# Attention heads of an adaLN block: the softmax sums' reciprocal moved from VectorE to GpSimd, and the turned rows copied through a staging buffer

## The chip, the cores and the metric

One core of one Trainium2 chip runs the whole program. The metric is the device time of one execution in microseconds (us). A "step" below is the work on four attention heads (one of sixteen such groups).

## The reference, cut to what matters

An adaLN block: a layer norm with modulation, an attention with 16 heads of width 8 over 4 sequences of 512 tokens, then a second modulated layer norm and an expert-choice feed-forward with 8 experts. Only the attention's end matters here:

```python
attn = jnp.einsum('bhqd,bhkd->bhqk', query, key) / scale
attn = jax.nn.softmax(attn, axis=-1)
out = jnp.einsum('bhqk,bhkd->bhqd', attn, value)
out = out.transpose(0, 2, 1, 3).reshape(b, s, d_model)
return out @ Wo_w + Wo_b
```

## The kernel before, in words

All buffers, waits and the order of each engine's instructions are written out by hand. The attention runs in 16 steps, s = 0 to 15 (`q` the sequence, `r` the group in it, `u = s % 2` the buffer). Steps 0 to 3 and 14, 15 are written out on most engines; those between run in hardware loops of two or four steps. In step s the engines work on several heads' groups at once:

- TensorE, in one fixed order: eight `max_unit`s of step s+2 (scores in bf16 parts, L1295), each into a pair of PSUM banks, for the row maxima; sixteen `exp_unit`s of step s (scores minus maximum, L1318), numbered n = 0 to 15; the products of exponentials and values (`weigh`, L1332), whose values carry a column of ones so that the softmax sum comes out as row HD; and `out_turn(s - 2)` (L1347), four transposes of the finished output `osb` into bank 2 or 0. In the middle of a step the order is: `exp_unit` 8, `weigh(…, 3)`, `out_turn`, `exp_unit` 9, `max_unit` 5, `exp_unit` 10 and 11, `max_unit` 6, `exp_unit` 12, `weigh(s, u, 0)`.
- VectorE: eight reductions of 1024 columns (`maxima`, L892). Between the fifth and sixth of them stands `copied(s - 2)` (L862): reciprocal of the turned sums (L867), copy of the turned rows into `An` (L870). `s_no` counts the copies. The transposes and `max_unit` 6 use the same pair of banks, so `max_unit` 6 waits for `s_no`.
- ScalarE: sixteen exponentials (L711), one copy of the output (`out_copy`, L698, ahead of exponential 9) and one of the turned maxima (L691).
- GpSimd, in the queue's order: `values` (L433, the values plus bias into `VA`), `max_parts` (L443 to L450, the maxima of a later step split into three bf16 parts), `scaled` (L463, the rows in `An` times the reciprocals in `rs`). Ahead of its loop it also makes the gates and adds a bias to `X` (L519), which stands between `scaled(0)` and `scaled(1)`; after `scaled(1)` come `values(4)` and `max_parts(5)`.
- SyncE issues the DMAs: keys and queries of a later step (L293), then six small ones that bring the parts of the maximum into `QB` (`load_max`, L301). `exp_unit` 0 of a step waits for those.

`exp_unit` n waits until ScalarE has read the bank that it writes; for n from 6 on that is written as a list, and the wait counts exponentials within the step:

```python
EXP_HELD = [-2, -1, 1, None, 3, 2] + [n - 2 for n in range(6, 2 * 2 * TC)]
...
pe.wait_ge(s_ex, 16 * s + EXP_HELD[n])
```

So `exp_unit` 12 waits until exponentials 0 to 9 of its step are done, and `weigh(s, u, 0)` behind it waits for the same count. `copied` serves steps' outputs 0 to 11; outputs 12 to 15 are divided on VectorE itself (`normed` and the code behind it).

Of the kernel before, what the change touches and what calls it, by code (L numbers as in the profile page):

```python
# [14 lines left out]
NH, HD = 16, 8  # L15
DC = 64
TC = L // 128
NS = NB * NH // 4
# [28 lines left out]
def build(nc, t, out):  # L47
    fp32, bf16, fp16, i32 = mybir.dt.float32, mybir.dt.bfloat16, mybir.dt.float16, mybir.dt.int32
    ACT = mybir.ActivationFunctionType
    ALU = mybir.AluOpType  # L50
    AX = mybir.AxisListType
    ds = bass.ds
# [6 lines left out]
    with ctx:  # L59
        def sb(name, shape, dt=fp32):  # L60
            return ctx.enter_context(nc.sbuf_tensor(name, shape, dt))

        def sem(name):
            return ctx.enter_context(nc.semaphore(name))
# [43 lines left out]
        VA = sb("VA", [128, 2, TC, 4, 32])  # L108
        osb = sb("osb", [128, 2, L])
        rs = sb("rs", [128, 2, 16])  # L110
        An = sb("An", [128, NB, TC, 4, 32])

        def carve():
# [22 lines left out]
        def flat(buf, letters):  # L136
# [57 lines left out]
        s_held = sem("s_held")  # L194
# [11 lines left out]
        l_e = [sem(f"l_e{r}") for r in range(4)]  # L206
        s_mx, s_mxd, s_mt, s_mn, s_pp, s_parts = (
            sem(n) for n in ("s_mx", "s_mxd", "s_mt", "s_mn", "s_pp", "s_parts"))
        s_sc, s_ex, s_va, s_pv, s_oe, s_ot, s_rs, s_no, s_an = (
            sem(n) for n in ("s_sc", "s_ex", "s_va", "s_pv", "s_oe", "s_ot", "s_rs", "s_no", "s_an"))  # L210
        s_prep, s_gp, s_xb = sem("s_prep"), sem("s_gp"), sem("s_xb")

        s_aT, s_aTe, s_y, s_x2 = (sem(n) for n in ("s_aT", "s_aTe", "s_y", "s_x2"))
# [159 lines left out]
        def _(pool):  # L373

            for s_ in (s_kt, s_qt, s_kf, s_u, s_qad, s_qf, s_ot, s_an, s_an):
                pool.sem_inc(s_, 1)
            nc.gpsimd.memset(ones[:], 1.0).then_inc(s_ones, 1)  # L377
            nc.gpsimd.memset(mhalf[:], -0.5).then_inc(s_const, 1)
            nc.gpsimd.memset(KB[:].rearrange("p r i t -> p (r i t)").bitcast(fp32), ONE_PAIR).then_inc(s_one, 1)
            nc.gpsimd.memset(VA[:], 0.0).then_inc(s_prep, 1)  # L380
# [72 lines left out]
            def an_place(s):  # L453
                if isinstance(s, int):
                    return An[:, s // 4, :, s % 4, :]
                return An[:, ds(s // 4, 1), :, ds(s % 4, 1), :].rearrange("p a q g c -> p (a q g) c")

            def scaled(s, u):

                pool.wait_ge(s_no, s + 1)  # L460
                pool.sem_inc(s_held, 1)
                a = an_place(s).rearrange("p q (j d) -> p q j d", d=HD)
                nc.gpsimd.tensor_tensor(  # L463
                    a, a, rs[:, u, :].rearrange("p (q j) -> p q j", j=4).unsqueeze(3).to_broadcast([128, TC, 4, HD]),
                    ALU.mult).then_inc(s_an, 1)

            gate_rows = modrow[:, :, :].rearrange("p b (j c) -> p b j c", c=D)[:, :, 0:4:3, :]
# [20 lines left out]
            def gates_use(n):  # L488
# [24 lines left out]
            values(3, 1)  # L513
            max_parts(4, 0)
            scaled(0, 0)

            pool.wait_ge(s_gate, 2)
            xv = X[:, :, :].rearrange("p (b c) d -> p b c d", b=NB)
            nc.gpsimd.tensor_tensor(xv, xv, bo_g[:].unsqueeze(2).to_broadcast([128, NB, TC, D]),  # L519
                                    ALU.add).then_inc(s_xb, 1)  # L520
            scaled(1, 1)
            with pool.Fori(2, NS // 2 - 1) as it:
                values(it * 2, 0)
                max_parts(it * 2 + 1, 1)
                scaled(it * 2 - 2, 0)
                values(it * 2 + 1, 1)
                max_parts(it * 2 + 2, 0)
                scaled(it * 2 - 1, 1)
# [249 lines left out]
        def _(dve):  # L778
# [83 lines left out]
            def copied(s, u):  # L862

                dve.wait_ge(s_ot, s + 2)
                dve.wait_ge(s_an, s + 1)
                o = ps[:, TURN_BANKS[u], :].rearrange("p (a d) -> p a d", d=32)
                nc.vector.reciprocal(rs[:, u, :].unsqueeze(2), o[:, :, HD:HD + 1]).then_inc(s_rs, 1)  # L867
                dst = (An[:, s // 4, :, s % 4, :] if isinstance(s, int) else
                       An[:, ds(s // 4, 1), :, ds(s % 4, 1), :].rearrange("p a q g c -> p (a q g) c"))
                nc.vector.tensor_copy(dst.rearrange("p q (j d) -> p q j d", d=HD),  # L870
                                      o.rearrange("p (q j) d -> p q j d", j=4)[:, :, :, 0:HD]).then_inc(s_no, 1)

            def normed(s):

                u = s % 2
                dve.wait_ge(s_ot, s + 2)
                dve.wait_ge(s_an, min(s + 1, 14))
                o = ps[:, LAST_TURN, :].rearrange("p (a d) -> p a d", d=32)
                nc.vector.reciprocal(rs[:, u, :].unsqueeze(2), o[:, :, HD:HD + 1]).then_inc(s_rs, 1)
                dve.wait_ge(s_rs, s + 1)  # L880
                nc.vector.tensor_tensor(
                    An[:, 3, :, s % 4, :].rearrange("p q (j d) -> p q j d", d=HD),
                    o.rearrange("p (q j) d -> p q j d", j=4)[:, :, :, 0:HD],
                    rs[:, u, :].rearrange("p (q j) -> p q j", j=4).unsqueeze(3).to_broadcast([128, TC, 4, HD]),
                    ALU.mult).then_inc(s_no, 1)
# [10 lines left out]
            def step(s, u, prev=True, more_max=True):  # L896
                for n in range(8):
                    if n == TURN_AT and prev:
                        copied(s - 2, u)
                    if more_max:  # L900
                        maxima(s + 2, u, n)
# [69 lines left out]
            a_out(2)  # L971
            residual(1)
            normed(12)
            normed_2(0)
            residual(2)
            normed_2(1)
            h2_out(0)
            normed_2(2)
            h2_out(1)
            normed(13)  # L980
            normed(14)
            h2_out(2)
            for h in range(2):
                cols = slice(8 * h, 8 * h + 8)
                dve.wait_ge(s_ot, NS + 1 + h)
                o = ps[:, LAST_O[h], 0:L // 2].rearrange("p (a d) -> p a d", d=32)
                nc.vector.reciprocal(rs[:, 1, cols].unsqueeze(2), o[:, :, HD:HD + 1]).then_inc(s_rs, 1)
                dve.wait_ge(s_rs, NS + h)
                nc.vector.tensor_tensor(
                    An[:, 3, 2 * h:2 * h + 2, 3, :].rearrange("p q (j d) -> p q j d", d=HD),  # L990
                    o.rearrange("p (q j) d -> p q j d", j=4)[:, :, :, 0:HD],
                    rs[:, 1, cols].rearrange("p (q j) -> p q j", j=4).unsqueeze(3).to_broadcast([128, 2, 4, HD]),
                    ALU.mult).then_inc(s_no, 1)
# [23 lines left out]
            for c in range(TC):  # L1017
                n = 3 * TC + c
# [713 lines left out]
```

## Time and profile before

| | |
|---|---|
| Median of 3 runs | 420.15 us (416.94 to 422.37) |
| Profiled execution, whole time | 417.25 us |
| Its span, first to last instruction | 415.5 us |
| Mean granted TensorE clock | 0.877 of full |
| TensorE / VectorE / ScalarE / GpSimd busy | 77% / 66% / 48% / 44% of the span |

The whole time holds 1.75 us more than the span, ahead of the first instruction and behind the last. All positions in the profile are microseconds from the span's start. The attention's steps stand at 66 to 239 us.

### The profile page before, as it was taken

How to read it: one execution, taken by the hardware profiler on the slowest of the kernel's cores; microseconds unless marked ns; L12 is line 12 of the kernel's file. 1: busy time of each engine (PE TensorE's matmuls, PEld its weight loads, DVE VectorE, ACT ScalarE, POOL GpSimd, SP SyncE). 2: the span in 40 equal slices, each digit the busy share in tenths (PEclk: the TensorE clock that was granted, in tenths of full speed). 3: DMA queues.
4: the chain of work that ended last, by engine and by line, in shares of the span. 5: the costliest groups of instructions: out<-in, count | busy, mean ns of one | idle time of the engine just before them, and what ended most of it. 6: DMA issues, size and time to landing. Idle time of an engine off the chain costs nothing.

```text
span 415.5 us, 7084 instructions
## 1 busy us (share of the span) xinstructions
PE 320.2 (77%) x2184; PEld 148.2 (36%) x2184; DVE 272.2 (66%) x545; ACT 201.4 (48%) x390; POOL 184.7 (44%) x216
## 2 busy tenths in 40 slices
PE   8899887999999999999999873112849799671930
PEld 6444542322223222222244252001426565541530
DVE  4589896899999999999967657776512232220210
ACT  1564523898888888888877611000303233220200
POOL 4367715377522222222222712000636887788662
PEclk9899897999999999999999995555759899995785
DMA  8345641011111111111006005100123555554331
GB/s 236 100 149 187 222 163 41 25 46 43 37 40 41 44 40 37 43 40 42 3 2 180 1 27 152 57 0 0 37 68 105 103 124 116 144 103 55 27 28 18
DMA packets 34488, 30.39 MB, mean 73 GB/s; under 512 B 5280, under 2 KB 28704, under 8 KB 34464
## 3 DMA queue, kind: packets, MB, share of 16 engines
q1 hardware_dynamic: 28320, 23.65, 18.3%
q0 software_dynamic: 6144, 6.43, 9.1%
q8 instruction: 14, 0.23, 0.2%
q14 instruction: 10, 0.08, 0.1%
HBM read 18.27 MB, written 11.60 MB: 72 GB/s over the span
## 4 chain that ended last, share of the span: by engine, by line
PE 48%; DVE 24%; POOL 11%; issue 10%; DMA 2%; ACT 2%; DVEq 0%; SPq 0%; POOLq 0%
PE ps L1332 13%; PE ps L1318 9%; POOL out L579 7%; PE ps L1295 7%; DVE mx L892 7%; PE ps L1617 5%; PE ps L1646 3%; DVE big L1040 3%; POOL ex L568 2%; PE ps L1188 2%; PE ps L1628 1%; DVE KB L928 1%; PE ps L1347 1%; DVE big L1139 1%; PE ps L1305 1%
## 5 line engine op out<-in xcount | busy, mean ns | idle before, releaser
L892 DVE TENSOR_REDUCE mx<-ps 128x2 f32<-128x1024 f32 x128 | 150.3, 1220 | 9.5 <-PE ps L1295 7.2
L711 ACT ACTIVATE big<-ps 128x512 f32<-128x512 f32 x256 | 135.8, 599 | 26.0 <-PE ps L1318 24.7
L1332 PE MATMUL ps<-big,VA 128*32 128x256 f32 (+1 forms) x744 | 74.3, 471 | 0.1
L1318 PE MATMUL ps<-QB,KB 51*128 51x512 bf16 x256 | 73.0, 388 | 1.3 <-ACT big L711 1.3
L1295 PE MATMUL ps<-KB,QB 48*128 48x512 bf16 x256 | 60.8, 391 | 3.9 <-ACT modrow L608 1.9
L568 POOL DMA_INDIRECT ex<-rows,idx x32 | 34.1, 1064 | 56.4 <-DVE idx L1144 40.5
L579 POOL DMA_INDIRECT out<-big,idx x32 | 50.6, 1580 | 14.0 <-issue 8.8
L768 ACT ACTIVATE big<-ps,b1c 128x512 f32<-128x512 f32 x32 | 21.8, 687 | 65.0 <-PE ps L1617 60.8
L1617 PE MATMUL ps<-big,w1s 128*128 128x512 f32 x64 | 35.5, 672 | 5.9 <-ACT big L768 4.7
L1318 PEld LDWEIGHTS ps<-QB,KB 51*128 51x128 bf16 x256 | 19.2, 94 | 47.4 <-ACT big L711 34.7
L1646 PEld LDWEIGHTS ps<-w2s,big 128*128 128x128 f32 x256 | 31.1, 200 | 6.9 <-issue 5.2
L1646 PE MATMUL ps<-w2s,big 128*128 128x128 f32 x256 | 31.6, 284 | 0.9 <-ACT big L768 0.9
L1155 DVE TENSOR_TENSOR big<-ps,b2r 128x256 f32<-128x256 f32 x16 | 6.8, 423 | 37.9 <-PE ps L1646 28.5
L443 POOL CAST mxp<-mxn 16x128 bf16<-16x128 f32 x16 | 4.5, 280 | 60.7 <-PE ps L1318 30.7
L1332 PEld LDWEIGHTS ps<-big,VA 128*32 128x32 f32 x744 | 14.6, 108 | 29.1 <-issue 18.8
L759 ACT ACTIVATE big<-ps 16x64 f32<-16x64 f32 (+1 forms) x2 | 0.5, 266 | 47.8 <-PE ps L1628 47.8
L463 POOL TENSOR_TENSOR An<-An,rs 128x128 f32 (+1 forms) x12 | 4.9, 405 | 40.5 <-DVE An L870 40.5
L1110 DVE COPY big<-ps 128x512 f32<-128x512 f32 x8 | 5.5, 691 | 25.2 <-PE ps L1606 18.9
L1591 PE MATMUL ps<-big,same_e 128*128 128x3 f16 x15 | 2.8, 187 | 24.6 <-DVE big L1040 24.6
L1295 PEld LDWEIGHTS ps<-KB,QB 48*128 48x128 bf16 x256 | 12.8, 93 | 24.8 <-DVE mx L892 11.1
L1188 PE MATMUL ps<-ones 128*128 128x256 bf16 x100 | 17.5, 331 | 1.7 <-POOL ones L377 1.7
L1617 PEld LDWEIGHTS ps<-big,w1s 128*128 128x128 f32 x64 | 11.8, 211 | 17.8 <-issue 9.2
(197 smaller groups left out, 421.4 us busy)
## 6 DMA issues: line engine op xcount, KB each, us to landing
KB<-k_parts SPq DMA_DIRECT2D x32, 96.0 KB
QB<-q_parts SPq DMA_DIRECT2D x32, 96.0 KB
w1s<-in_w SPq DMA_DIRECT2D x8, 256.0 KB
w2s<-in_w SPq DMA_DIRECT2D x8, 256.0 KB
k_parts<-big SPq DMA_DIRECT2D x4, 384.0 KB, 3.2
q_parts<-big SPq DMA_DIRECT2D x4, 384.0 KB, 4.8
QB<-mxp SPq DMA_DIRECT2D x96, 2.0 KB
rows<-rw SPq DMA_DIRECT2D x1, 1088.0 KB, 6.0
```

What stands on the lines that cost most here:

```text
L568: pool.indirect_dma_start(out=ex[:, e % 2, c, :], out_offset=None, in_=rows_dram, in_offset=bass.IndirectOffsetOnAxis(ap=idx[:, e, c:c + 1 ...
L579: pool.indirect_dma_start(out=out_rows, out_offset=bass.IndirectOffsetOnAxis(ap=idx[:, e, c:c + 1], axis=0), in_=ys[:, e % 2, c, :], in_of ...
L711: nc.scalar.activation(PT[:, u, 2 * i + half, kc, :], ps[:, EXP_BANKS[n], :], ACT.Exp, scale=SCALE).then_inc(s_ex, 1)
L768: nc.scalar.activation(hid[:, u, f, :], ps[:, 1 + f, :], ACT.Gelu, bias=bias).then_inc(s_gelu, 1)
L892: nc.vector.tensor_reduce(mx[:, u, :].rearrange("p (h a) -> p h a", h=2)[:, :, n], ps[:, max_bank(s, u, n):max_bank(s, u, n) + 2, :], AX.X ...
L1040: ins = nc.vector.tensor_scalar(ge3[:, j, :], sv, now[:, j:j + 1].bitcast(fp32), None, ALU.is_ge, ALU.add, accum_out=cnt3[:, j:j + 1])
L1188: mm(ps[:, bank, 0:256], warm_x[:, 0:128], warm_x, start=True, stop=True)
L1295: ins = mm(ps[:, max_bank(s, u, n) + half, :], QB[rows, r, i, qc * 128:(qc + 1) * 128], KB[rows, r, i, :], start=True, stop=True)
L1318: mm(ps[:, EXP_BANKS[n], :], KB[rows, r, i, kc * 128:(kc + 1) * 128], QB[rows, r, i, :], start=True, stop=True).then_inc(s_sc, 1)
L1332: ins = mm(ps[32 * j:32 * j + 32, 6, cols], VA[:, u, kc, j, :], PT[:, u, j, kc, cols], start=kc == 0 and not cols.start, stop=kc == TC - 1 ...
L1617: mm(ps[:, 1 + f, :], w1s[:, u, f * 128:(f + 1) * 128], exT[:, u, :], start=True, stop=True).then_inc(s_up, 1)
L1646: ins = mm(ps[:, 5 + h, at * 128:(at + 1) * 128], hid[:, u, f, c * 128:(c + 1) * 128], w2s[:, u, f, :], start=f == 0, stop=f == FC - 1)
```

## The change

`copied` no longer takes the reciprocal and no longer writes `An`. It makes one copy of rows and sums, nine columns for each of sixteen (query tile, head) pairs, into a new buffer `turned` of two halves. `scaled` on GpSimd then takes the reciprocal itself, as the sums to the power of a constant -1 (`mone`, filled at the program's start), waits for that by a new semaphore `s_inv`, and multiplies `turned` with it into `An`. The waits on `s_rs` in the two places that still take the reciprocal on VectorE count from another start.

```diff
+        turned = sb("turned", [128, 2, 16, HD + 1])
+        mone = sb("mone", [128, 16])
...
             nc.gpsimd.memset(ones[:], 1.0).then_inc(s_ones, 1)
+            nc.gpsimd.memset(mone[:], -1.0)
...
                 pool.wait_ge(s_no, s + 1)
                 pool.sem_inc(s_held, 1)
-                a = an_place(s).rearrange("p q (j d) -> p q j d", d=HD)
+                nc.gpsimd.tensor_tensor(rs[:, u, :], turned[:, u, :, HD], mone[:], ALU.pow).then_inc(s_inv, 1)
+                pool.wait_ge(s_inv, s + 1)
+                pool.sem_inc(s_held, 1)
                 nc.gpsimd.tensor_tensor(
-                    a, a, rs[:, u, :].rearrange("p (q j) -> p q j", j=4).unsqueeze(3).to_broadcast([128, TC, 4, HD]),
+                    an_place(s).rearrange("p q (j d) -> p q j d", d=HD),
+                    turned[:, u, :, 0:HD].rearrange("p (q j) d -> p q j d", j=4),
+                    rs[:, u, :].rearrange("p (q j) -> p q j", j=4).unsqueeze(3).to_broadcast([128, TC, 4, HD]),
                     ALU.mult).then_inc(s_an, 1)
...
                 o = ps[:, TURN_BANKS[u], :].rearrange("p (a d) -> p a d", d=32)
-                nc.vector.reciprocal(rs[:, u, :].unsqueeze(2), o[:, :, HD:HD + 1]).then_inc(s_rs, 1)
-                dst = (An[:, s // 4, :, s % 4, :] if isinstance(s, int) else
-                       An[:, ds(s // 4, 1), :, ds(s % 4, 1), :].rearrange("p a q g c -> p (a q g) c"))
-                nc.vector.tensor_copy(dst.rearrange("p q (j d) -> p q j d", d=HD),
-                                      o.rearrange("p (q j) d -> p q j d", j=4)[:, :, :, 0:HD]).then_inc(s_no, 1)
+                nc.vector.tensor_copy(turned[:, u], o[:, :, 0:HD + 1]).then_inc(s_no, 1)
...
-                dve.wait_ge(s_rs, s + 1)
+                dve.wait_ge(s_rs, s - 11)
...
-                dve.wait_ge(s_rs, NS + h)
+                dve.wait_ge(s_rs, 4 + h)
```

## Rows read from the trace of the kernel before

**Rows 1.** The page's head: busy time of the engines

```profile
PE 320.2 (77%) x2184; PEld 148.2 (36%) x2184; DVE 272.2 (66%) x545; ACT 201.4 (48%) x390; POOL 184.7 (44%) x216
```

**Rows 2.** Busy time in the stretch of steps 4 to 13 (PE, PEld, DVE, ACT, POOL)

```profile
105.45:207.90 102.45, 101.63 (x853) 30.86 (x850) 98.48 (x101) 91.53 (x181) 24.94 (x61) 1.00 0.11 37
```

**Rows 3.** VectorE's groups in that stretch: busy us, mean ns, idle before

```profile
L892 DVE TENSOR_REDUCE mx<-ps 128x2 f32<-128x1024 f32 x81 | 95.1, 1220 | 1.8
L870 DVE COPY An<-ps 128x128 f32 x10 | 2.9, 291 | 1.5 <-issue 0.8
L867 DVE RECIPROCAL rs<-ps 128x16 f32<-128x16 f32 x10 | 2.6, 257 | 0.6
```

**Rows 4.** Chain that ended last, step 10's middle: start, us, what

```profile
178.02 0.30 DVE An L870
...
178.37 0.39 PE ps L1295 x2
```

**Rows 5.** Timeline, step 10: reciprocal, exp_unit 10 and 11, copy, weights and matmul of exp_unit 12

```profile
177.61 0.26 DVE L867 RECIPROCAL rs<-ps 128x16 f32<-128x16 f32 x1
...
177.78 0.45 PE L1318 MATMUL ps<-QB,KB 51*128 51x512 bf16 x2
...
178.02 0.29 DVE L870 COPY An<-ps 128x128 f32 x1 [0.16 <-issue]
...
178.49 0.09 PEld L1318 LDWEIGHTS ps<-QB,KB 51*128 51x128 bf16 x1
178.60 0.38 PE L1318 MATMUL ps<-QB,KB 51*128 51x512 bf16 x1
```

**Rows 6.** Timeline, step 10: exponential 9 on ScalarE

```profile
177.84 0.60 ACT L711 ACTIVATE big<-ps 128x512 f32<-128x512 f32 x1 [0.28 <-PE ps L1318]
```

**Rows 7.** Timeline, step 11, the same places, and max_unit 6 (L1295)

```profile
187.82 0.26 DVE L867 RECIPROCAL rs<-ps 128x16 f32<-128x16 f32 x1
...
188.08 0.45 PE L1318 MATMUL ps<-QB,KB 51*128 51x512 bf16 x2
...
188.22 0.29 DVE L870 COPY An<-ps 128x128 f32 x1
...
188.57 0.39 PE L1295 MATMUL ps<-KB,QB 48*128 48x512 bf16 x2
188.78 0.09 PEld L1318 LDWEIGHTS ps<-QB,KB 51*128 51x128 bf16 x1
```

**Rows 8.** GpSimd instructions by line: duration ns min/median/max (power, product)

```profile
L387 POOL TENSOR_TENSOR rstd<-var,mhalf x4: 1006/1010/1045, 7.1 to 13.8; 128x4 f32<-128x4 f32 x4
L390 POOL TENSOR_TENSOR nmr<-negm,rstd x3: 198/198/216, 12.0 to 14.9; 128x4 f32<-128x4 f32 x3
```

**Rows 9.** GpSimd's timeline ahead of its loop: behind scaled(0), to max_parts(5)

```profile
103.36 4.53 POOL L519 TENSOR_TENSOR X<-X,bo_g 128x2048 f32<-128x2048 f32 x1
107.86 0.40 POOL L463 TENSOR_TENSOR An<-An,rs 128x128 f32<-128x128 f32 x1
108.22 0.44 POOL L433 TENSOR_TENSOR VA<-Vall,bv_row 128x128 f32 x1
111.51 0.28 POOL L443 CAST mxp<-mxn 16x128 bf16<-16x128 f32 x1 [2.84 <-ACT mxn L691]
...
112.45 0.28 POOL L448 CAST mxp<-mxr 16x128 bf16<-16x128 f32 x1 [0.17 <-POOL mxr L445]
112.81 0.42 POOL L450 TENSOR_TENSOR mxp<-mxr,mxp 16x128 bf16<-16x128 f32 x1
```

**Rows 10.** SyncE's timeline: load_max(5), issue of six DMAs

```profile
113.37 4.14 SPq L301 DMA_DIRECT2D QB<-mxp  x6
```

**Rows 11.** DMA engines' busy share from 117.5 to 119.9 us, 40 slices of 0.06 us

```profile
DMA  1000000000010000000000000000000000000000
```

**Rows 12.** TensorE's weight load of exp_unit 0 at the start of step 5

```profile
119.54 0.10 PEld L1318 LDWEIGHTS ps<-QB,KB 51*128 51x128 bf16 x1
```

**Rows 13.** GpSimd's timeline in a step of the loop: scaled, values, max_parts

```profile
189.02 0.40 POOL L463 TENSOR_TENSOR An<-An,rs 128x128 f32 x1 [3.99 <-DVE An L870]
189.80 0.46 POOL L433 TENSOR_TENSOR VA<-Vall,bv_row 128x128 f32 x1 [0.38 <-issue]
193.50 0.28 POOL L443 CAST mxp<-mxn 16x128 bf16<-16x128 f32 x1 [3.24 <-PE ps L1318]
```

More of the change, by code:

```diff
@@ L208, in build @@
             sem(n) for n in ("s_mx", "s_mxd", "s_mt", "s_mn", "s_pp", "s_parts"))
-        s_sc, s_ex, s_va, s_pv, s_oe, s_ot, s_rs, s_no, s_an = (
-            sem(n) for n in ("s_sc", "s_ex", "s_va", "s_pv", "s_oe", "s_ot", "s_rs", "s_no", "s_an"))
+        s_sc, s_ex, s_va, s_pv, s_oe, s_ot, s_rs, s_no, s_an, s_inv = (
+            sem(n) for n in ("s_sc", "s_ex", "s_va", "s_pv", "s_oe", "s_ot", "s_rs", "s_no", "s_an", "s_inv"))
         s_prep, s_gp, s_xb = sem("s_prep"), sem("s_gp"), sem("s_xb")
```

## The prediction

> **What bounds the kernel now.** I began with the page's head: TensorE is busy 77% of the span and VectorE 66%, which says little, because the stages differ [rows 1]. The busy time of the stretch of steps 4 to 13, where ten of the twelve changed copies lie, says more: TensorE is occupied for 101.63 of 102.45 us at full clock, VectorE for 98.48, ScalarE for 91.53 and GpSimd for only 24.94 [rows 2]. So VectorE looks nearly full, and an edit that takes an instruction off it looks like a gain. The groups of VectorE show what is to be had: the reciprocal is 0.257 us, the copy 0.291 us, and almost nothing is idle [rows 3].
>
> Then I read the chain that ended last inside one step. It goes through TensorE nearly everywhere, and passes over the edited place: the copy, then max_unit 6 (L1295) right behind it [rows 4]. The edit lies on the path, with a price that depends on what else max_unit 6 and the instructions behind it wait for. That is in the timeline, read instruction by instruction in two neighbouring steps [rows 5 to 7].
>
> **VectorE's side, the gain.** In step 10 the reciprocal started at 177.61 and the copy at 178.02, 0.41 later, since register work stood between them; the copy ended at 178.31, and max_unit 6 began at 178.37, 0.06 behind it [rows 4, 5]. The new copy can start where the reciprocal did. It moves 144 columns for 128: between 0.291 (nothing for the columns) and 0.291 x 144/128 = 0.327 us; I take 0.31, the middle. It ends at 177.92, 0.39 earlier, and max_unit 6 is released at 177.98.
>
> How much of that does TensorE keep? In step 11 exp_unit 10 and 11 run from 188.08 to 188.53; one such matmul takes 0.38, so exp_unit 11 began at 188.15, and as 512 columns at 2.4 GHz (the clock granted in this stretch, at 1.00 [rows 2]) are 0.21 us, max_unit 6 could have begun at 188.36. It began at 188.57 [rows 7]: held for 0.2 us. In step 10 the same working gives 178.23 - 0.38 + 0.21 = 178.06 against 178.37 [rows 5], held for 0.3. If nothing else held the queue, twelve copies would win 6 x (0.2 + 0.3) = 3.0 us.
>
> But the next instruction is exp_unit 12, which by its list waits for exponential 9. That one runs on ScalarE from 177.84, released by exp_unit 9, to 178.44 [rows 6], and exp_unit 12 loads its weights at 178.49, 0.05 behind it, though its matmul starts only at 178.60 because max_unit 6 came late [rows 5]. Exponential 9 doesn't move: exp_unit 9 stands ahead of all that is edited. So exp_unit 12 can win only 178.60 - 178.49 = 0.11 us in step 10. In step 11 the load is at 188.78 and the matmul follows it at once, so it wins 0.01 [rows 7]. The instruction behind it, weigh, waits for the same count, and the order is fixed, so this is what the step wins. **A wait for ScalarE takes the place of the one for VectorE.** Sum: 6 x 0.11 + 6 x 0.01 = 0.7 us. What is late next on VectorE is the sixth reduction, held by max_unit 5 instead of by the copy; it stays off the path.
>
> **GpSimd's side, the cost.** Each step adds a power of 128x16 and a wait on its result. The trace has no power of that size. Four columns take 1.01 us (1.045 at most), while a product of four columns takes 0.198 [rows 8]. Lower bound: 1.01, if the cost is all per instruction. Upper bound: 4 x 1.045 = 4.18. If the part above a product's goes by columns, it is 0.20 + 16 x (1.01 - 0.20)/4 = 3.44 us. I take 3.44: the product's own row shows that a call costs 0.2 and not 1.0, so 0.8 us is the arithmetic of four columns. The Trainium skill, "GPSIMD Engine Reference", section 2.1, describes an elementwise instruction there as a software loop whose bound is the number of elements behind a short dispatch; by that rule too the sum would be 3.44, and no row of this trace has a second width to show it.
>
> Queued behind the power are the product, values and max_parts, and for max_parts wait SyncE's six small DMAs and exp_unit 0 of a later step. In the loop the cover is wide: GpSimd is idle 3.24 us ahead of max_parts, whose start is set elsewhere [rows 13]. In step 11 the copy now ends at 187.82 + 0.31 = 188.13 [rows 7]. The product starts at 188.13 + 0.17 for the wait (as the 0.17 of L448 [rows 9]) + 3.44 + 0.51 for the second wait and the address (what lay between the old copy's end at 188.51 and the product at 189.02 [rows 7, 13]) = 192.25, that is 3.23 later than 189.02. Cost: nothing, up to a power of 3.5 us; beyond that the DMAs' own slack covers 1.3 us more (next paragraph), so up to 4.8 us.
>
> Ahead of the loop the cover is thinner, because scaled(0) and scaled(1) both stand ahead of max_parts(5) with the 4.53 us addition to X between them, and the queue is filled from 103.0 to 108.67, followed by 2.84 us of idling [rows 9]. Two powers, each with 0.17 for its wait, bring 2 x 3.61 = 7.2 us; 2.84 are absorbed and max_parts(5) is 4.4 late. Its end at 113.23 is followed by the six issues, 113.37 to 117.51 [rows 9, 10]; their last packets run at about 118.2 [rows 11], and exp_unit 0 of step 5 loads weights at 119.54 [rows 12]: 1.3 us of slack. **TensorE stalls once, at the start of step 5, for 4.4 - 1.3 = 3.1 us.** By the bounds: 0 for 1.01 us (2 x 1.18 < 2.84), and 8.7 - 4.1 = 4.6 for 4.18. The stall begins once the power exceeds (2.84 + 1.3)/2 - 0.17 = 1.9 us. values(4), also later by 7.2, ends near 115.9, ahead of the product of step 4 at about 117.
>
> The filling of mone costs a memset while GpSimd waits for the first statistics: nothing. The changed counts of s_rs cost nothing: the reciprocals of outputs 0 to 11 no longer count.
>
> **Sum.** 417.25 - 0.7 + 3.1 = 419.6 us for the profiled execution. That stands 2.9 below the median of the runs; against the median it is 420.15 + 2.4 = 422.5 us.
>
> **The rivals.**
> 1. The power is short (1.01 to about 1.9 us). No stall; 420.15 - 0.7 = 419.4. For: the arithmetic may be piped over columns. Against: the 0.2 us product. The Trainium skill's same page, section 4.1, calls GpSimd about 2 times slower than VectorE on two-input elementwise work. As a mechanism of this kernel, twice the reciprocal's 0.257 is 0.51 us, which gives the same 419.4; by that rule the trace disagrees, as four columns already take 1.01.
> 2. ScalarE doesn't hold exp_unit 12, and TensorE keeps all of the earlier copy: 420.15 - 3.0 = 417.2 with a short power, 420.3 with a long one. Against: the weight load 0.05 behind exponential 9 [rows 5, 6].
> 3. Slower: the power is so long that max_parts is late in every step of the loop. It decides from 4.8 us. At 5.5 us ten steps lose 0.7 each, step 5's start 11.3 - 4.1 = 7.2, less the 0.7 won: 420.15 + 13.5 = 433.7. For: the sums are read 36 bytes apart, of which no power row exists. Against: it is above four times the four-column price.
>
> **How the numbers follow.** Forecast (a power of 2.6 to 4.2 us) 0.50; rival 1, with the powers up to 2.6, 0.30; rival 2 0.08; rival 3 0.08; something not thought of 0.04. The forecast's own range is 420.9 to 424.1. The range must reach rival 1 at 419.4, and the runs shown scatter by 2 to 3 us: 417.8 to 425.2. It leaves out most of rivals 2 and 3. A change of 2% (8.4 us) is about what a measurement of this kernel can tell from none; only rival 3 and half of the unforeseen go beyond it: faster 0.02, within 0.90, slower 0.08.
>
> **What the profile after would show.** The copy at about 0.31 us starting where the reciprocal did; exp_unit 12's matmul right behind its weight load in every step, 0.05 behind exponential 9; pairs of steps 0.12 shorter than before; a power of about 3.4 us on GpSimd; max_parts(5) near 116 and a gap on TensorE at the start of step 5. I am wrong if the power's price doesn't go by columns, or if steps shorten by 0.2 or more each.

## The result and the profile after

The changed kernel took 424.46 us (median of 26 runs, 419.62 to 430.83), the kernel before 419.75 us (26 runs, 415.53 to 424.86). The ratio is 1.0104, with a 95% interval of 1.0074 to 1.0134: slower by 4.4 us, within 3.1 to 5.6. The forecast was 2.4 us slower, which lies below that interval. The prediction's whole range (417.8 to 425.2) held the time, the forecast's own (420.9 to 424.1) did not. The ratio compares the fast executions of both kernels while the medians are of all, and the profiled execution of the changed kernel is a slow one (427.52 us, 3.1 above its median), so what it shows behind the attention is not taken for the change.

First the small part that came as forecast. The timeline of the changed kernel's step 10, from exp_unit 9 to exp_unit 12 (start, us, engine, line, tile, shape, count, and in brackets the idle time and who ended it):

```profile
184.06 0.39 PE L1321 MATMUL ps<-QB,KB 51*128 51x512 bf16 x1
...
184.25 0.31 DVE L874 COPY turned<-ps 128x144 f32<-128x144 f32 x1
...
184.43 0.46 PE L1321 MATMUL ps<-QB,KB 51*128 51x512 bf16 x2
184.49 1.09 ACT L718 ACTIVATE big<-ps 128x512 f32<-128x512 f32 x2 [0.28 <-PE ps L1321]
...
184.65 0.46 PE L1298 MATMUL ps<-KB,QB 48*128 48x512 bf16 x2
...
184.74 2.91 POOL L465 TENSOR_TENSOR rs<-turned,mone 128x16 f32<-128x16 f32 x1 [3.37 <-DVE turned L874]
185.13 0.09 PEld L1321 LDWEIGHTS ps<-QB,KB 51*128 51x128 bf16 x1 [0.42 <-ACT big L718]
185.14 0.39 PE L1321 MATMUL ps<-QB,KB 51*128 51x512 bf16 x1
```

The lines moved by a few: L1321 is the old L1318 (exp_unit), L1298 the old L1295 (max_unit), L874 the one copy, L718 the exponentials (9 and 10 stand in one line, x2). The copy takes 0.31 us and max_unit 6 now begins 0.22 us after exp_unit 10, where it began 0.59 and 0.49 after it in [rows 4, 5] and [rows 7]. Yet exp_unit 12 loads its weights only at 185.13, with 0.42 idle, released by "ACT big L718": exponential 9 began at 184.49, and at 0.60 each [rows 6] it ended at 185.09. Before, max_unit 6 held the matmul of exp_unit 12 longer than its weights did, by 0.11 in step 10 and by 0.01 to 0.02 in step 11 [rows 5, 7].

Now the loss. GpSimd ahead of its loop, to be laid beside [rows 9]:

```profile
103.09 2.92 POOL L465 TENSOR_TENSOR rs<-turned,mone 128x16 f32<-128x16 f32 x1
106.19 0.41 POOL L468 TENSOR_TENSOR An<-turned,rs 128x128 f32<-128x128 f32 x1 [0.18 <-POOL rs L465]
106.56 4.55 POOL L526 TENSOR_TENSOR X<-X,bo_g 128x2048 f32<-128x2048 f32 x1
111.05 2.93 POOL L465 TENSOR_TENSOR rs<-turned,mone 128x16 f32<-128x16 f32 x1
114.16 0.41 POOL L468 TENSOR_TENSOR An<-turned,rs 128x128 f32<-128x128 f32 x1 [0.18 <-POOL rs L465]
114.83 0.46 POOL L436 TENSOR_TENSOR VA<-Vall,bv_row 128x128 f32 x1 [0.26 <-issue]
115.23 0.28 POOL L446 CAST mxp<-mxn 16x128 bf16<-16x128 f32 x1
...
116.53 0.41 POOL L453 TENSOR_TENSOR mxp<-mxr,mxp 16x128 bf16<-16x128 f32 x1
```

The 2.84 us of idling ahead of max_parts(5) are gone, and it ends at 116.94 instead of 113.23. What hangs on it is in the chain that ended last (start, us, what):

```profile
116.53 0.42 POOL mxp L453
...
116.98 0.70 SPq L303
...
120.48 1.69 DMA QB<-mxp
122.18 0.12 issue
122.30 0.76 PE ps L1321 x2
```

and in TensorE's timeline, where the weights of [rows 12] had been loaded at 119.54:

```profile
119.53 0.60 PE L1298 MATMUL ps<-KB,QB 48*128 48x512 bf16 x2
122.30 0.76 PE L1321 MATMUL ps<-QB,KB 51*128 51x512 bf16 x2 [2.18 <-DMA QB<-mxp]
```

exp_unit 0 of step 5 starts at 122.30. It and the next matmul take 0.76 us together; two such took 0.45 in [rows 5]. That slowness is the part which I had not forecast, and the busy times of the stretches around it show it (us, then busy of PE, PEld, DVE, ACT, POOL; behind them the granted clock of TensorE, DMA share, GB/s). To be compared with [rows 2], where the clock is 1.00 throughout:

```profile
105.45:119.00 13.55, 13.48 (x113) 4.11 (x115) 12.84 (x13) 11.91 (x24) 12.60 (x11) 1.00 0.10 31
119.00:122.30 3.30, 1.12 (x13) 0.22 (x12) 2.38 (x3) 1.52 (x3) 1.68 (x3) 1.00 0.02 3
122.30:132.70 10.40, 10.40 (x52) 2.26 (x53) 4.81 (x4) 5.30 (x11) 1.39 (x4) 0.51 0.12 41
132.70:214.00 81.30, 81.03 (x680) 24.40 (x678) 77.15 (x72) 72.95 (x144) 41.39 (x56) 1.00 0.11 36
```

TensorE sits idle for 2.18 us, and directly behind that its clock is granted at 0.51, the lower of its two levels (1.2 GHz), for 10.4 us. In that stretch VectorE and ScalarE are busy for half as long as usual: everything runs at TensorE's pace.

The lengths of the steps, from the start of exp_unit 0 of one to that of the next, put prices on both (all read off the timelines; "sum" is steps 1 to 13):

| kernel | steps 2, 3 | step 4 | step 5 | steps 6 to 12 | sum |
|---|---|---|---|---|---|
| before | 10.32, 10.20 | 10.30 | 10.20 | 10.29, 10.20 by turns | 132.64 |
| after | 10.20, 10.20 | 12.75 | 14.50 | 10.20 | 138.87 |

So in the steps of this execution: 0.6 us won by shorter steps, 2.55 lost by the wait, 4.3 by the half clock, 6.2 lost in all. That is more than the 4.4 us that the runs show as the usual loss; **after_again** below says why.

### The profile page after: what moved, and what is told of

Its sections match the earlier page's. It is cut to its first block, busy times and chain, and to the rows that moved or that the text cites. A ratio compares the mean times of both kernels' runs of the same rounds, so it can differ in the third digit from the quotient of the medians.

```text
span 425.7 us, 7073 instructions
## 1 busy us (share of the span) xinstructions
PE 327.9 (77%) x2184; PEld 150.3 (35%) x2184; DVE 271.0 (64%) x533; ACT 201.8 (47%) x390; POOL 219.9 (52%) x229
## 4 chain that ended last, share of the span: by engine, by line
PE 45%; DVE 20%; POOL 18%; issue 9%; DMA 4%; ACT 1%; SPq 1%; DVEq 0%; POOLq 0%
PE ps L1335 13%; PE ps L1321 10%; POOL out L586 10%; PE ps L1298 6%; POOL ex L575 4%; DVE mx L895 3%; DVE big L1043 3%; PE ps L1620 2%; PE ps L1191 2%; PE ps L1350 2%; DMA out<-big,idx 2%; PE ps L1631 1%; POOL rs L465 1%; DVE KB L931 1%; POOL X L526 1%
## 5 line engine op out<-in xcount | busy, mean ns | idle before, releaser
L718 ACT ACTIVATE big<-ps 128x512 f32<-128x512 f32 x256 | 135.9, 598 | 32.1 <-PE ps L1321 30.9
L1335 PE MATMUL ps<-big,VA 128*32 128x256 f32 (+1 forms) x744 | 78.3, 494 | 0.1
L1321 PE MATMUL ps<-QB,KB 51*128 51x512 bf16 x256 | 75.1, 399 | 3.9 <-DMA QB<-mxp 2.2
L1298 PE MATMUL ps<-KB,QB 48*128 48x512 bf16 x256 | 62.8, 397 | 2.9 <-ACT modrow L615 1.9
L465 POOL TENSOR_TENSOR rs<-turned,mone 128x16 f32<-128x16 f32 x12 | 35.0, 2915 | 33.7 <-DVE turned L874 33.7
L1321 PEld LDWEIGHTS ps<-QB,KB 51*128 51x128 bf16 x256 | 19.3, 95 | 56.7 <-ACT big L718 41.2
L1298 PEld LDWEIGHTS ps<-KB,QB 48*128 48x128 bf16 x256 | 13.1, 94 | 20.0 <-DVE mx L895 10.3
```

Of the source, the lines that this page charges most:

```text
L465: nc.gpsimd.tensor_tensor(rs[:, u, :], turned[:, u, :, HD], mone[:], ALU.pow).then_inc(s_inv, 1)
L718: nc.scalar.activation(PT[:, u, 2 * i + half, kc, :], ps[:, EXP_BANKS[n], :], ACT.Exp, scale=SCALE).then_inc(s_ex, 1)
L1298: ins = mm(ps[:, max_bank(s, u, n) + half, :], QB[rows, r, i, qc * 128:(qc + 1) * 128], KB[rows, r, i, :], start=True, stop=True)
L1321: mm(ps[:, EXP_BANKS[n], :], KB[rows, r, i, kc * 128:(kc + 1) * 128], QB[rows, r, i, :], start=True, stop=True).then_inc(s_sc, 1)
L1335: ins = mm(ps[32 * j:32 * j + 32, 6, cols], VA[:, u, kc, j, :], PT[:, u, j, kc, cols], start=kc == 0 and not cols.start, stop=kc == TC - 1 ...
```

## The experiments

**late_add**: the changed kernel without the wait.

```diff
-            pool.wait_ge(s_gate, 2)
-            nc.gpsimd.tensor_tensor(xv, xv, bo_g..., ALU.add).then_inc(s_xb, 1)
             scaled(1, 1)
-            with pool.Fori(2, NS // 2 - 1) as it:
+            values(4, 0)
+            max_parts(5, 1)
+            pool.wait_ge(s_gate, 2)
+            nc.gpsimd.tensor_tensor(xv, xv, bo_g..., ALU.add).then_inc(s_xb, 1)
+            scaled(2, 0)
+            values(5, 1)
+            max_parts(6, 0)
+            scaled(3, 1)
+            with pool.Fori(3, NS // 2 - 1) as it:
```

> The changed kernel with the 4.5 us addition to X moved from between scaled(0) and scaled(1) to behind max_parts(5), the first turn of GpSimd's loop being written out for it. Theory A (the cost of the change is the one late max_parts(5), through TensorE's wait at the start of step 5 and the half clock that follows it): steps 4 and 5 both take 10.20 us like the others, the clock stays whole from step 3 to step 13, and the time is 0.7 us below before (about 419.0, ratio 0.998). Theory B (the power also costs in the loop, or later, in a way the steps do not show): the stall goes but 1 us or more of the loss stays, 420.7 or above.

Measured: ratio to before 0.9996 (0.9947 to 1.0045), steps 2 to 12 all 10.20 us (sum 132.03), and the clock whole in the stretch of [rows 2]. GpSimd is busy for 57.27 us there and not 24.94, and nothing is late:

```profile
105.45:207.90 102.45, 102.12 (x858) 31.32 (x854) 97.81 (x91) 92.01 (x182) 57.27 (x73) 1.00 0.12 37
```

```profile
110.29 0.46 POOL L436 TENSOR_TENSOR VA<-Vall,bv_row 128x128 f32<-128x128 f32 x1
111.87 0.28 POOL L446 CAST mxp<-mxn 16x128 bf16<-16x128 f32 x1 [1.12 <-issue]
...
113.56 4.52 POOL L529 TENSOR_TENSOR X<-X,bo_g 128x2048 f32<-128x2048 f32 x1
```

The stretch and the steps are theory A. The loss is gone from the time too: the changed kernel's interval (1.0074 to 1.0134) lies wholly above this one. But the time can't tell 0.6 us won from nothing, and its interval reaches past 420.7 us, where theory B begins, so against a smaller cost elsewhere only the steps speak.

**late_add_before**: the same move in the kernel before, the counterpart.

> The kernel before with nothing but the late addition to X (the move that rids the changed kernel of its wait). By theory A there was no wait to be rid of: steps 10.20 and 10.30 as before, ratio 1.000, so the 1% between the changed kernel and the one with the late addition is the removed wait and not a gain of the move. By theory B the move is worth something by itself: ratio 0.997 or less.

Measured: ratio 1.0014 (0.9969 to 1.0059), steps 10.30 and 10.20 by turns, sum 132.62. The move by itself is worth nothing.

**two_powers**: the cost without the change.

```diff
             def scaled(s, u):
                 pool.wait_ge(s_no, s + 1)
                 pool.sem_inc(s_held, 1)
+                if isinstance(s, int):      # s = 0 and 1 only
+                    nc.gpsimd.tensor_tensor(spare[:], rs[:, u, :], mone[:], ALU.pow).then_inc(s_inv, 1)
+                    pool.wait_ge(s_inv, s + 1)
```

> The kernel before, with reciprocal and copy on VectorE as they were, and one power of 128x16 into a spare buffer, with a wait, put ahead of scaled(0) and of scaled(1) only. Theory A (the whole loss comes from these two): steps keep 10.20 and 10.30 us by turns, step 4 takes about 12.8, step 5 about 14.5, and the time is 0.7 above the changed kernel, ratio to before about 1.015. Theory B (the loss comes from the powers of all steps, or from the staging copy): ratio under 1.005.

Measured: ratio 1.0126 (1.0059 to 1.0193); steps 2 to 5 take 10.32, 10.20, 12.53 and 14.50, those behind them 10.29 and 10.20 by turns, sum 139.16. Two powers outside the loop make the whole loss, the half clock with it; the stretch shown lies in step 5, which began at 125.62:

```profile
126.30:136.50 10.20, 10.20 (x54) 2.38 (x48) 4.88 (x5) 5.44 (x11) 1.39 (x4) 0.50 0.13 41
```

**busy_wait**: the wait without the idleness.

```diff
-            with pe.Fori(1, NB - 1) as q:
+            for q in range(1, NB - 1):
                 for r in range(4):
-                    step(q, r)
+                    step(q, r, busy=22 if (q, r) == (1, 1) else 0)
...
                 max_of(0)
+                if busy:
+                    pe.wait_ge(s_ex, 16 * s + EXP_HELD[0])
+                    stay_warm(busy, EXP_BANKS[0])
                 exp_unit(q, r, 0)
```

> The changed kernel with 22 spare matmuls of 256 columns (22 x 0.107 = 2.35 us) put ahead of exp_unit 0 of step 5, where TensorE otherwise waits for the DMAs, and with the loop over sequences 1 and 2 written out on TensorE for that. Theory A (idleness of about 2.5 us takes the clock down for the next 10.2 us, and that costs 4.3 us beside the 2.55 of the wait): step 4 keeps its 12.75 us, step 5 goes from 14.5 back to 10.2, the time is 4.3 below the changed kernel. Theory B (the clock falls for a reason of its own, or step 5 is slow because VectorE and GpSimd have to catch up): step 5 stays above 12 us.

Measured: ratio to before 1.0066 (1.0027 to 1.0106), against 1.0104 (1.0074 to 1.0134) for the changed kernel. That is 1.6 us less by the middle values, with intervals that overlap, and not the 4.3 less that theory A named: the time does not prove the clock's part, and speaks against one as large as 4.3. The steps do show it. Step 4 took 13.02 and step 5 9.97, 22.99 together, where the changed kernel has 27.25; sum 134.63. The sum of the two steps is theory A's to 0.1 us, and the spare matmuls stand where the idleness was, with the clock of the ten microseconds around and behind them:

```profile
123.53 2.58 PE L1191 MATMUL ps<-ones 128*128 128x256 bf16 x22
```

```profile
122.00:132.00 10.00, 10.00 (x90) 4.21 (x87) 7.19 (x7) 6.79 (x14) 3.54 (x7) 1.00 0.13 42
```

It stays at 1.00 although exp_unit 0 comes as late as in the changed kernel. TensorE's loop written out leaves the other steps at 10.20, so it has no part in that. The 22 matmuls took 2.58 us and not 2.35, so step 4 is longer by 0.27 and step 5 begins with less left to catch up.

**after_again**: the changed kernel, unaltered, once more.

> The changed kernel once more, unaltered, for one more look at steps 4 and 5. If the half clock always follows the wait, step 4 is 12.75 and step 5 is 14.5 us, as in the profile at hand. If it depends on where the clock's periods fall in an execution, step 5 is between 10.2 and 14.5, and the measured loss of 4.4 us is a mean of both.

Measured: 421.44 us, step 4 12.75, step 5 12.74. The wait is the same to the hundredth, and the half clock is shorter:

```profile
122.00:129.00 7.00, 7.00 (x41) 1.63 (x42) 3.24 (x3) 3.53 (x7) 1.39 (x4) 0.54 0.17 57
129.00:136.00 7.00, 6.96 (x59) 1.85 (x54) 6.17 (x7) 6.31 (x13) 3.53 (x3) 1.00 0.02 3
```

It lasted some 7 us instead of 10.4 and cost 2.5 instead of 4.3. So the steps lose 4.5 us here and 6.2 in the first profile, and the measured 4.4 (3.1 to 5.6) agrees better with the shorter: with 0.6 won and 2.55 lost by the wait it leaves about 2.5 for the clock. The 4.3 was seen in executions of 427.52 and 429.20 us (two_powers), both above the medians of their kernels, and in widths, whose time can't be placed. Two profiles of one kernel don't say how often each length comes.

**widths**: the price of a power.

```diff
+            for _ in range(2):
+                for n in (1, 4, 8, 16, 32, 64, 128):
+                    look(ALU.pow, n)
+            for _ in range(2):
+                for n in (16, 64):
+                    look(ALU.pow, n, far[:, 0:n, HD])
+            for _ in range(2):
+                for n in (4, 16, 128):
+                    look(ALU.mult, n)
```

> The changed kernel with GpSimd powers (3.0 to the -1) of 1, 4, 8, 16, 32, 64 and 128 columns, packed, then of 16 and 64 columns read 36 bytes apart, and products of 4, 16 and 128 columns, one after the other with waits, behind the last scatter. The time is longer by their sum and not compared. Two widths are known: 1.01 us for 4 and 2.91 for 16 columns. Theory A (a fixed part and a price by columns): 0.38 + 0.158 per column, so 0.54 for 1, 1.64 for 8, 5.4 for 32, 10.5 for 64, 20.6 for 128, and the same for columns 36 bytes apart. Theory B (the two points differ in something else, as the distance between the columns): packed 16 columns take another time than 2.91.

Measured, some widths of the first round and the strided 16 columns:

```profile
418.81 0.58 POOL L613 TENSOR_TENSOR w_out_t<-w_in,mone 128x1 f32<-128x1 f32 x1
...
420.56 1.64 POOL L613 TENSOR_TENSOR w_out_t<-w_in,mone 128x8 f32<-128x8 f32 x1
...
422.28 2.90 POOL L613 TENSOR_TENSOR w_out_t<-w_in,mone 128x16 f32<-128x16 f32 x1
...
425.25 5.43 POOL L613 TENSOR_TENSOR w_out_t<-w_in,mone 128x32 f32<-128x32 f32 x1
...
430.76 10.55 POOL L613 TENSOR_TENSOR w_out_t<-w_in,mone 128x64 f32<-128x64 f32 x1
...
505.64 2.90 POOL L613 TENSOR_TENSOR w_out_t<-w_in,mone 128x16 f32<-128x16 f32 x1
```

The last line is the one with its columns 36 bytes apart. Each column adds 0.16 us ((10.55 - 2.90)/48), whatever the distance of the columns, on top of some 0.35 to 0.4. Theory A held for every width.

**two_powers_8** and **two_powers_12**: how much GpSimd may be late.

```diff
-  ... spare[:], rs[:, u, :], mone[:], ALU.pow ...
+  ... spare[:, 0:8], rs[:, u, 0:8], mone[:, 0:8], ALU.pow ...     (12 in the other)
```

> The kernel before with two spare powers ahead of the loop, as in two_powers, but of 8 columns: 1.64 us each by the measured law. Theory A (max_parts(5) has 2.84 us of idle time and the DMAs 1.3 us of slack ahead of exp_unit 0, 4.1 together): 2 x 1.64 and the waits, some 3.6 us, are covered, step 4 stays at 10.3, the clock stays whole. Theory B (every late microsecond of GpSimd is paid): step 4 is over 11 us.

> The same with 12 columns: 2.27 us each by the law, with the waits 4.9 us, 0.7 above the 4.1 of cover. Step 4 takes 10.9 to 11.1 us by theory A. Open is the clock: if a wait of 0.7 us is enough to take it down, step 5 takes 12.7 to 14.5 us; if not, 10.2 to 10.3.

Measured, 8 columns: steps 4 and 5 10.30 and 10.20, sum 132.62, as before to 0.02 us: all covered. With 12 columns step 4 takes 11.26, step 5 10.08, sum 133.48. The extra of step 4 is 0.96 and not 0.7, so the cover is nearer 3.9 than 4.1; and behind this shorter wait (TensorE sits idle for 0.6 us) the clock stays whole:

```profile
123.60:134.00 10.40, 10.40 (x87) 3.12 (x86) 9.20 (x11) 9.00 (x18) 2.26 (x6) 1.00 0.13 41
```

**copy_first**: is it the engine or the order?

```diff
                 nc.vector.tensor_copy(turned[:, u], o[:, :, 0:HD + 1]).then_inc(s_no, 1)
+                dve.wait_ge(s_no, s + 1)
+                nc.vector.reciprocal(rs[:, u, :], turned[:, u, :, HD]).then_inc(s_inv, 1)
...
-                nc.gpsimd.tensor_tensor(rs[:, u, :], turned[:, u, :, HD], mone[:], ALU.pow).then_inc(s_inv, 1)
```

> The changed kernel with the reciprocal back on VectorE, but behind the staging copy and from the staging buffer, so max_unit 6 still waits for the copy alone; GpSimd has only the product. Theory A (the steps win because the copy no longer stands behind the reciprocal, and the place of the reciprocal is of no matter): all steps 10.20 us, no wait and no half clock in steps 4 and 5, 0.7 below before, 1.0 of ratio less 0.002. Theory B (the win needs VectorE's time): VectorE does the same work as before and more, and the steps go back to 10.25 on average or above.

Measured: ratio 1.0019 (0.9974 to 1.0063); steps 2 to 12 are 10.20 but for step 6, which took 11.12; sum 132.92. VectorE does no less than before (copy 0.308 and reciprocal 0.253 us, against 0.291 and 0.257) and the steps shorten by the same 0.1: theory A by the steps, the win is one of order. The time can't show it. Step 6 waited for a DMA of its maxima that came late in this execution (3.59 us from the last issue's start, where the changed kernel's chain has 1.69):

```profile
140.48 3.59 DMA QB<-mxp
144.07 0.12 issue
144.19 0.59 PE ps L1322 x2
```

Whether the edit has a part in that is open; one large packet of the instruction queue ran in between, and no run tells whether it is the cause. The step's 0.92 extra is what 1.9 us more of landing leaves behind about 1.0 of slack.

**late_add_swap9** and **swap9_before**: is exp_unit 12 held by exponential 9?

```diff
+                exp_unit(q, r, 9)
                 if prev2:
                     out_turn(s - 2, u)
-                exp_unit(q, r, 9)
```

> The kernel with the late addition to X, and on TensorE exp_unit 9 ahead of out_turn instead of behind it, in every step. Theory A (exp_unit 12 is held by exponential 9, which is released by exp_unit 9): exponential 9 comes up to 0.37 us earlier, right behind the output copy, and exp_unit 12 is then held by the copy on VectorE again, 0.15 earlier than now: steps of 10.05 us, 1.8 us less over twelve steps, ratio to before about 0.994. Theory B (exp_unit 12 is not held by exponential 9, the sum of TensorE's own work is): steps stay at 10.20.

> The kernel before with exp_unit 9 ahead of out_turn, nothing else. Theory A (two waits stand side by side, VectorE's copy and exponential 9, and the later one counts): here reciprocal and copy both stand behind the turn, which comes 0.21 later, so max_unit 6 and exp_unit 12 come later by about that: steps of 10.4 to 10.45, 2 us more, ratio about 1.005. Theory B (ScalarE alone holds the step): steps shorten, below 10.2.

Measured: late_add_swap9 has a ratio of 0.9952 (0.9916 to 0.9989), 2.0 us faster than before by its middle value (its steps show 1.1 of that); it is the only kernel here whose interval lies below 1. Steps take 10.22 and 10.13 by turns, 9.96 for step 13 instead of 10.03, sum 131.72, and step 14 13.72 for 13.91. swap9_before has 1.0093 (1.0042 to 1.0144), steps of 10.61 and 10.51, sum 136.44. The directions are theory A's, against each other as forecast; the sizes are not: 0.03 us per step won for the 0.15 expected, 0.3 lost for 0.15 to 0.2. The timeline of late_add_swap9 tells who holds what:

```profile
176.71 0.59 ACT L724 ACTIVATE big<-ps 128x512 f32<-128x512 f32 x1
...
177.18 0.31 DVE L880 COPY turned<-ps 128x144 f32<-128x144 f32 x1 [0.42 <-PE ps L1356]
...
177.54 0.10 PEld L1304 LDWEIGHTS ps<-KB,QB 48*128 48x128 bf16 x2 [0.44 <-DVE turned L880]
...
177.77 0.38 PE L1327 MATMUL ps<-QB,KB 51*128 51x512 bf16 x1
```

Exponential 9 is done at 177.30, 0.47 ahead of exp_unit 12, so ScalarE no longer holds it. The copy ends at 177.49 and max_unit 6 follows 0.05 behind: the VectorE wait is back, because the turn, and with it the copy, comes later. That the copy started 0.12 us behind the turn's end at 177.06, where I had counted on almost nothing, takes most of the gain away.

## Why the prediction was right in sign and range, and where it failed

**VectorE's side: right, in mechanism and size.** 0.31 us for the copy (0.307 to 0.309 in twelve), exp_unit 12 held by exponential 9, every step from 2 to 12 at 10.20 where nothing waits (late_add): 0.6 us won for 0.7 forecast, by the steps; no run's time is fine enough to show it. Reading only who waited for the copy would have promised 3.0, so rival 2 fell.

**The price of a power: right in kind, wrong by 0.53 us.** I took the part above a product's 0.198 for the price of four columns, 0.20 each. It is 0.16 each, and the fixed part of a power is nearly twice a product's: 2.91 us, not 3.44. The Trainium skill, "GPSIMD Engine Reference", describes an elementwise instruction there as an ordinary loop (section 2.1) with the number of elements for its bound (section 3.1). The trace agrees with that form from 1 to 64 columns (0.58 to 10.55). Rival 1, the short power, fell, and so did rival 3: no power in the steps came near 4.8 us.

**The cover in the loop: right.** GpSimd idles 0.76 us ahead of max_parts where it idled 3.24 [rows 13], and the steps are 10.20:

```profile
188.16 0.41 POOL L468 TENSOR_TENSOR An<-turned,rs 128x128 f32 x1 [0.51 <-POOL rs L465]
188.63 0.46 POOL L436 TENSOR_TENSOR VA<-Vall,bv_row 128x128 f32 x1
189.85 0.28 POOL L446 CAST mxp<-mxn 16x128 bf16<-16x128 f32 x1 [0.76 <-PE ps L1321]
```

**The wait at step 5: right in place, 2.55 us for 3.1.** Two powers shorter by 0.53 make it 1.1 less. The DMAs' slack was over-read by 0.3: I took the last packets [rows 11] for the landing, some 0.7 behind the issue's end, while the landing came 1.69 behind the start of the last issue (0.64 long), that is 1.05 behind its end, and the matmul 0.12 later, 1.17 behind it. The Trainium skill, "DMA: Bandwidth & Descriptors", in its breakdown of the fixed cost, given there for a DMA of GpSimd's path, says that the semaphore only rises once the last byte is confirmed as landed; the trace agrees for these of SyncE, whose waiter starts 0.4 to 0.5 us behind the last packet. The rest, 0.2, is register work on GpSimd ahead of values(4).

**What was missing: the clock.** The step that failed is the sentence "TensorE stalls once, at the start of step 5, for 4.4 - 1.3 = 3.1 us" as the whole price. It took the wait for the loss. The wait costs 2.55, and the half clock that TensorE is granted behind it 4.3 in one profile and 2.5 in the other: the larger or an equal part. busy_wait, which keeps the wait and fills it, removes that part from the steps (steps 4 and 5 take 22.99 us and not 27.25); two_powers, which has nothing of the change but the wait, has all of it. The error of 0.5 in the wait partly hid this, which is luck; with the right wait and no clock the forecast would have been 1.9, further below the measured interval. That the range held the time is luck in part too: it was wide for rival 1 and for the scatter of the runs, and no term of it stood for the clock. The Trainium skill, "TensorE: Matmul & The Clock Gate", Part 1, says that an idle TensorE falls back to 1.2 GHz; the trace agrees (0.51 behind 2.18 us of idling), and I hadn't asked it of this wait.

What stays open: the difference behind the steps in the first profile. The spans differ by 10.2 us, the steps by 6.2. Of the other 4, part lies at the attention's end, where the clock (the number behind the busy times) was whole in the profile before and low for a part in the one after:

```profile
232.00:248.50 16.50, 11.98 (x89) 6.34 (x87) 9.62 (x29) 5.32 (x12) 5.74 (x5) 1.00 0.06 17
```

```profile
238.50:255.00 16.50, 13.18 (x76) 5.46 (x74) 7.99 (x20) 5.01 (x11) 4.67 (x4) 0.79 0.00 1
```

In the last step, from exp_unit 0 to exp_unit 15, that is 1.55 us: 13.71 us at a granted clock of 0.86 after, 12.16 at 1.00 before. It doesn't take the wait: two_powers_8, whose steps are those of before, has 13.70 at 0.85, and after_again, which has the wait, has 12.16 at 1.00. What sets it is open, as is the remainder of the 4; the difference of the medians has no room for 4 us of it.

## What to carry to other kernels

Price a wait of TensorE in two parts, its length and the clock behind it, and look for the one place where the cover is thin rather than at the average: here ten steps had 3.2 us of idle time and hid a 2.9 us instruction, and two calls outside the loop lost everything. Ask of each wait that is shortened which other wait of the next instructions comes last already; and before moving work to a slower engine, try only to put it behind the instruction that others wait for: copy_first did that and had the same 10.20 us steps.

## What the hardware showed that I had not expected

- A power on GpSimd costs 0.16 us per column of 128 partitions on top of some 0.35 to 0.4 us, packed or 36 bytes apart, where a product of 128 columns takes 0.45 in all (widths).
- Waits at the start of step 5 in which TensorE sat idle for 1.9 to 2.2 us were followed by the half clock in each of the four profiles that had one unfilled (after, two_powers and widths with some 10 us of it, after_again with about 7). The one with 12-column powers, 0.6 us idle, was not followed by it.
- The matmul that waits for the last of the small DMAs starts 1.17 us behind the end of its issue and some 0.4 to 0.5 behind its last packet (after), and once in these profiles 1.9 us later still (copy_first).
